# A second score quad ahead of a branch, and low-rank factors moved to the preamble, in a fused attention and feed-forward kernel

**Trace summary.** One profiled execution on the slowest core, in us unless ns is written; L12 is line 12 of the kernel. 1 busy time (PEld: TensorE's weight loads), 2 busy tenths in 40 slices (PEclk: granted clock), 3 DMA queues, 4 the chain that ended last, 5 costly groups with the idle time before them and its releaser, 6 DMA issues.

```text
span 85.3 us, 1891 instructions; the slowest of 8 cores (84.6 to 85.3 us)
## 1 busy us (share of the span) xinstructions
PE 75.8 (89%) x782; PEld 35.5 (42%) x782; DVE 39.7 (47%) x116; ACT 68.7 (81%) x67; POOL 19.8 (23%) x40
## 2 busy tenths in 40 slices
PE   2977768599999999999989799999999999999960
PEld 1324312223233343232443355554555556567950
DVE  4888999999910000031030269510315606629650
ACT  1968608999999999999998899999998997901620
POOL 5567030082899991000000000000000000000030
PEclk9999999999999999999999999999999999999999
DMA  0948200288896975000000000000000000000004
GB/s 2 210 70 163 76 0 12 27 96 171 137 146 151 141 179 79 0 0 0 4 8 0 0 0 0 8 0 0 0 8 0 0 0 0 8 0 0 0 0 123
DMA packets 3803, 3.87 MB, mean 45 GB/s; under 512 B 1472, under 2 KB 2896, under 8 KB 3792
## 3 DMA queue, kind: packets, MB, share of 16 engines
q1 hardware_dynamic: 3360, 3.39, 21.7%
q10 hardware_dynamic: 432, 0.33, 1.9%
HBM read 1.09 MB, written 0.26 MB: 16 GB/s over the span
## 4 chain that ended last, share of the span: by engine, by line
PE 73%; ACT 7%; DVE 7%; DMA 5%; issue 3%; POOL 2%; SPq 0%; DVEq 0%; ACTq 0%
PE psum L622 34%; PE psum L603 14%; PE psum L544 9%; ACT E L480 7%; PE psum L674 5%; DMA X<-in_x 5%; PE psum L677 3%; POOL rstd L414 2%; PE psum L638 2%; PE psum L663 1%; DVE o_sb L994 1%; PE psum L652 1%; PE psum L670 1%; DVE XT L880 1%; DVE XN L820 1%
## 5 line engine op out<-in xcount | busy, mean ns | idle before, releaser
L480 ACT ACTIVATE E<-psum 128x1536 f32<-128x1536 f32 (+3 forms) x49 | 57.4, 1269 | 2.1 <-PE psum L603 1.7
L622 PE MATMUL psum<-E,V 128*32 128x256 f32 (+1 forms) x440 | 34.0, 421 | 0.6 <-DVE o_sb L994 0.5
L622 PEld LDWEIGHTS psum<-E,V 128*32 128x32 f32 x440 | 11.2, 109 | 14.1 <-issue 6.1
L603 PE MATMUL psum<-QT,KT 32*128 32x256 f32 (+1 forms) x160 | 15.7, 360 | 0.1
L603 PEld LDWEIGHTS psum<-QT,KT 32*128 32x128 f32 x160 | 8.4, 182 | 14.6 <-ACT E L480 8.4
L450 POOL TENSOR_TENSOR y<-projected,X 128x256 f32<-128x256 f32 x1 | 0.7, 721 | 49.3 <-ACT projected L492 49.3
L544 PE MATMUL psum<-Q_with_shift,K 32*128 32x512 f32 x56 | 8.0, 640 | 1.5 <-ACT E L480 1.2
L503 PE MATMUL psum<-warm 128*128 128x512 bf16 x17 | 5.9, 493 | 1.5 <-DVE warm L790 1.5
L1022 DVE COPY uT<-psum 16x512 f32<-16x512 f32 x1 | 0.7, 679 | 13.9 <-PE psum L646 13.9
L480 ACT ACTIVATE E<-psum,shift_all 128x512 f32<-128x512 f32 (+1 forms) x2 | 2.1, 1112 | 3.2 <-PE psum L709 3.2
L544 PEld LDWEIGHTS psum<-Q_with_shift,K 32*128 32x128 f32 x56 | 2.2, 182 | 5.4 <-ACT E L480 4.9
(11 more groups left out here) (113 smaller groups left out, 77.9 us busy)
## 6 DMA issues: line engine op xcount, KB each, us to landing
KT<-KS SPq DMA_DIRECT2D x6, 256.0 KB, 4.8
QT<-QS SPq DMA_DIRECT2D x6, 128.0 KB, 4.9
X<-in_x SPq DMA_DIRECT2D x2, 128.0 KB, 3.4
X<-in_x ACTq DMA_DIRECT2D x2, 128.0 KB, 3.6
w_fc<-in_L_ffn_w_fc SPq DMA_DIRECT2D x1, 256.0 KB, 4.2
w_proj<-in_L_ffn_w_proj SPq DMA_DIRECT2D x1, 256.0 KB, 4.6
out<-y SPq DMA_DIRECT2D x1, 128.0 KB, 1.8
out<-y SPq DMA_DIRECT2D x1, 64.0 KB, 1.7
```

Of the source, the lines that this page charges most:

```text
L480: nc.scalar.activation(E[:, at:at + banks, columns], scores[:, :, columns], ACT.Exp, bias=shift_all[:, 0:1] if n < UNSHIFTED else 0.0).the ...
L603: last = nc.tensor.matmul(bank(bank_of(s))[:, width * i:width * (i + 1)], KT[rows, g - 1, P * jt:P * (jt + 1)], QT[rows, g - 1, P * q[0]:P ...
L622: last = nc.tensor.matmul(o_bank[VW * h:VW * (h + 1), columns], V[:, jt, HG * g + h, :], E[:, at, width * i + of_unit.start:width * i + of ...
```

**Timings so far.**

| what | before |
|---|---|
| device time, median of 3 | 87.39 us (87.33 to 87.91) |
| span of the profiled execution, slowest of 8 cores | 85.3 us |
| spans of the eight cores | 84.6 to 85.3 us |
| granted TensorE clock, mean of the core shown | 1.000 |
| TensorE (PE) busy | 75.8 us (89%) |
| ScalarE (ACT) busy | 68.7 us (81%) |
| ACT busy, exponentials of L480 with three of its forms | 57.4 us |
| share of the chain of waits: PE / ACT / DVE | 73% / 7% / 7% |
| busy from 16.0 to 28.9 us: PE / ACT | 12.59 / 12.59 of 12.90 us |
| busy from 28.9 to 37.0 us: PE / ACT | 8.06 / 8.05 of 8.10 us |
| busy from 37.0 to 47.6 us: PE / ACT | 9.80 / 10.29 of 10.60 us |
| busy from 47.6 to 76.0 us: PE / ACT | 28.29 / 25.59 of 28.40 us |

**Computes.**

```python
def attn(inputs, rotation_params, entangle_params):
    x = inputs.reshape(B, T, 16, 8).transpose(0, 2, 1, 3)
    q = x * rotation_params[None, :, None, :]
    k = x * entangle_params[None, :, None, :]
    w = softmax(einsum('bhid,bhjd->bhij', q, k) / sqrt(8), axis=-1)
    return einsum('bhij,bhjd->bhid', w, x).transpose(0, 2, 1, 3).reshape(B, T, 128)

def bitlinear(x, w_latent):
    scale = clip(mean(abs(w_latent), axis=1, keepdims=True), 1e-05, None)
    tern = clip(round(w_latent / scale), -1.0, 1.0)
    return x @ (tern * scale).T

def ffn(x, fast_b, w_fc, w_proj, u, v, gate):
    h = bitlinear(x, w_fc) + gate * (x @ v.T @ fast_b.T @ u.T)
    r = maximum(h, 0.0)
    return bitlinear(r * r, w_proj)

x = x + attn(layernorm(x), ...)
x = x + ffn(layernorm(x), ...)
```

**Change tried.** TensorE now scores the first two quads with the unshifted queries before the branch: the second goes between the load of the flag and the branch. The load no longer asserts the flag's range. The small matmul that used to release ScalarE after the branch is gone; a semaphore raised after the branch (`s_clear`) does this. The exponentials of both quads now add the shift as their bias. The transposes of `u` and the product of `fast_b` and `v` run in the preamble, in banks 3 and 5, and ScalarE copies both out ahead of its first exponential. In the loop one step makes the low-rank product, at unit 4, and one copy reads it. The five later warm-up matmuls are gone, and the pieces of the first heads' values product are spread anew.

```diff
--- before.py
+++ after.py
@@ -54,7 +54,6 @@
 SHIFT_LIMIT = 40.0
 FETCH_BLOCK = 256
 CLEARED_BY_DVE = 3
-LOW_RANK_PARTS = [slice(0, HC // 2), slice(HC // 2, HC)]
 
 
 ALL = range(OT)
@@ -137,22 +136,23 @@
                for i, jt in enumerate(tiles) for h in range(HG)})
 
 
-UNSHIFTED = len(first_runs(0))
+AHEAD = 2
+UNSHIFTED = FIRST_EXPS[AHEAD]
 
 
 OUT_AT = [12, 23]
-LOW_RANK_AT = [4, 6, 8, 9]
+LOW_RANK_AT = 4
 
 
 
 PIECES = [(0, None)] + [(jt, half) for jt in range(1, TILES) for half in range(QN)]
-BEHIND_TILE = [0, 1, 1, 2, 1, 2, 2]
-BEHIND_FIRST_UNIT, BEHIND_RING = 1, 2
-BEHIND_UNIT = {0: 2, 2: 1}
+BEHIND_TILE = [0, 1, 2, 1, 2, 2, 0]
+BEHIND_FIRST_UNIT, BEHIND_RING = 4, 2
+BEHIND_UNIT = {0: 1}
 W_AT = [16, 20]
 FFN_T_AT = 25
 FFN_H_AT = [27, 29]
-WARM_UP = [12, 2, 1, 2]
+WARM_UP = [12]
 
 
 def build(nc, x_in, rot, ent, fast_b, w_fc, w_proj, u_in, v_in, gate, out):
@@ -175,6 +175,7 @@
         rows_ps = [bank(4), bank(5)]
         sums_ps = aux_ps[:, 0:TILES * H]
         bounds_ps = aux_ps[:, P:2 * P]
+        u_ps, fbv_ps = bank(3)[0:RANK, :], rows_ps[1][0:RANK, 0:C]
 
         tail_h = [bank(c)[:, 0:QW] for c in range(HC)]
         tail_att, tail_t = bank(HC), bank(HC + 1)[:, 0:QW]
@@ -281,6 +282,7 @@
         s_vone = sem("s_values_ones")
         s_v = [sem(f"s_values{g}") for g in range(GROUPS)]
         s_lt = sem("s_low_rank_product")
+        s_factors = sem("s_low_rank_factors_copied")
         s_lr = sem("s_low_rank_copied")
 
         s_S = sem("s_scores")
@@ -313,6 +315,7 @@
         c_add = sem("c_attention_added")
         m_max = sem("m_maxima")
         m_made, m_read = sem("m_made"), sem("m_read")
+        s_clear, m_rescored = sem("s_tiles_ahead_may_be_read"), sem("m_tiles_ahead_scored_again")
 
         block = ctx.enter_context(nc.Block())
 
@@ -472,7 +475,14 @@
                 nc.scalar.activation(squares[:, OWN * i:OWN * (i + 1)], rows_ps[i], ACT.Square).then_inc(s_sq, 1)
             nc.scalar.copy(XT[:, OWN:T], rows_ps[1]).then_inc(s_xc[1], 1)
 
+            act.wait_ge(s_lt, 1)
+            nc.scalar.copy(uT[:, :], u_ps).then_inc(s_factors, 1)
+            act.wait_ge(s_lt, 2)
+            act.wait_ge(s_lw, 32)
+            nc.scalar.activation(fbv[:, :], fbv_ps, ACT.Copy, scale=gate_c[:, 0:1]).then_inc(s_factors, 1)
+
             act.wait_ge(s_bias, 1)
+            act.wait_ge(s_clear, 1)
             for n, (first, banks, at, columns, scored) in enumerate(EXPS):
 
                 act.wait_ge(s_S, scored)
@@ -527,7 +537,11 @@
 
             transpose_rows(0)
             transpose_rows(1)
-            warm_up(WARM_UP[1], bank(1))
+
+            pe.wait_ge(s_fbu, 32)
+            for c in range(HC):
+                last = nc.tensor.transpose(u_ps[:, P * c:P * (c + 1)], u_sb[:, c, :], ident[:, :])
+            last.then_inc(s_lt, 1)
 
             pe.wait_ge(s_hw, 1)
             pe.wait_ge(s_sq, 2)
@@ -545,12 +559,14 @@
                                             start=True, stop=True, tile_position=(QUAD_ROWS * h, 0))
                 return last
 
-            warm_up(WARM_UP[2], bank(1))
+            pe.wait_ge(s_lw, 32)
+            pe.wait_ge(s_xc[1], 1)
+            nc.tensor.matmul(fbv_ps, fbT[:, :], v_sb[:, :], start=True, stop=True).then_inc(s_lt, 1)
             pe.wait_ge(s_bound, 1)
             nc.tensor.matmul(bounds_ps, bounds[:, :].to_broadcast([P, P]), ident[:, :], start=True, stop=True).then_inc(s_bb, 1)
             pe.wait_ge(s_q0, 1)
             pe.wait_ge(s_k0, 1)
-            score_quad(0, Q0)
+            score_quad(0, Q0).then_inc(s_S, 1)
 
             def maxima():
 
@@ -565,7 +581,7 @@
 
 
                 pe.wait_ge(s_k0, 3)
-                pe.wait_ge(s_xc[1], 1)
+                pe.wait_ge(s_S, AHEAD)
                 for moved in s_moved:
                     pe.wait_ge(moved, 16 * 2 * GP)
                 for g in range(GROUPS):
@@ -638,19 +654,10 @@
                     last = nc.tensor.transpose(ps[:, P * t:P * (t + 1)], o_sb[r % 2][:, P * t:P * (t + 1)], ident[:, :])
                 last.then_inc(s_to, 1)
 
-            def low_rank_step(i):
-                take_aux((s_lr, 1 + i))
-                if i == 0:
-                    pe.wait_ge(s_fbu, 32)
-                    for c in range(HC):
-                        last = nc.tensor.transpose(aux_ps[0:RANK, P * c:P * (c + 1)], u_sb[:, c, :], ident[:, :])
-                elif i == 1:
-                    pe.wait_ge(s_lw, 32)
-                    last = nc.tensor.matmul(aux_ps[0:RANK, 0:C], fbT[:, :], v_sb[:, :], start=True, stop=True)
-                else:
-                    for c in range(HC)[LOW_RANK_PARTS[i - 2]]:
-                        last = nc.tensor.matmul(aux_ps[:, P * c:P * (c + 1)], uT[:, P * c:P * (c + 1)], fbv[:, :],
-                                                start=True, stop=True)
+            def low_rank_product():
+                take_aux((s_lr, 1))
+                for c in range(HC):
+                    last = nc.tensor.matmul(aux_ps[:, P * c:P * (c + 1)], uT[:, P * c:P * (c + 1)], fbv[:, :], start=True, stop=True)
                 last.then_inc(s_lt, 1)
 
             def transpose_weights(i):
@@ -683,8 +690,8 @@
                 last.then_inc(s_fc, 1)
 
             def other_work(n):
-                if n in LOW_RANK_AT:
-                    low_rank_step(LOW_RANK_AT.index(n))
+                if n == LOW_RANK_AT:
+                    low_rank_product()
                 if n in OUT_AT:
                     r = OUT_AT.index(n)
                     pe.wait_ge(s_ev, r + 1)
@@ -701,22 +708,24 @@
                     hidden_half(i, aux_ps)
 
             pe.wait_ge(s_flag, 1)
-            general = pe.value_load(flag[0:1, 0:1], min_val=0, max_val=1)
+            general = pe.value_load(flag[0:1, 0:1])
+
+            pe.wait_ge(s_k0, 2)
+            pe.wait_ge(s_xc[0], 1)
+            pe.wait_ge(s_xc[1], 1)
+            pe.wait_ge(s_factors, 2)
+            score_quad(1, Q0).then_inc(s_S, 1)
             with pe.If(general == 1):
                 maxima()
-                score_quad(0, Q0S)
-
-            nc.tensor.matmul(aux_ps[:, 0:P], warm[:, 0:P], warm[:, 0:P], start=True, stop=True).then_inc(s_S, 1)
-
-            pe.wait_ge(s_xc[0], 1)
-            pe.wait_ge(s_xc[1], 1)
-            warm_up(WARM_UP[3], rows_ps[0])
+                for jt in range(AHEAD):
+                    score_quad(jt, Q0S).then_inc(m_rescored, 1)
+                pe.wait_ge(m_rescored, AHEAD)
+            pe.sem_inc(s_clear, 1)
+
             pe.wait_ge(s_q0, 2)
-            for jt in range(TILES - 1):
-
-
-                if jt > 0:
-                    pe.wait_ge(s_E, FIRST_EXPS[jt] + 1)
+            for jt in range(AHEAD - 1, TILES - 1):
+
+                pe.wait_ge(s_E, FIRST_EXPS[jt] + 1)
                 if jt + 1 == OT:
                     pe.wait_ge(s_k0, 3)
                 score_quad(jt + 1, Q0S).then_inc(s_S, 1)
@@ -1017,20 +1026,13 @@
                                     else (late_channels(rows, where), late_channels(att, where)))
                     nc.vector.tensor_tensor(out=target, in0=target, in1=term, op=ALU.add).then_inc(done, 1)
 
-            def low_rank_factors():
-                dve.wait_ge(s_lt, 1)
-                nc.vector.tensor_copy(uT[:, :], aux_ps[0:RANK, :]).then_inc(s_lr, 1)
-                dve.wait_ge(s_lw, 32)
-                dve.wait_ge(s_lt, 2)
-                nc.vector.tensor_scalar(fbv[:, :], aux_ps[0:RANK, 0:C], gate_c[:, 0:1], None, ALU.mult).then_inc(s_lr, 1)
-                for i, part in enumerate(LOW_RANK_PARTS):
-                    dve.wait_ge(s_lt, 3 + i)
-                    nc.vector.tensor_copy(low_rank[:, part, :].rearrange("p t c -> p (t c)"),
-                                          aux_ps[:, C * part.start:C * part.stop]).then_inc(s_lr, 1)
+            def low_rank_copy():
+                dve.wait_ge(s_lt, 3)
+                nc.vector.tensor_copy(low_rank[:, :, :].rearrange("p t c -> p (t c)"), aux_ps).then_inc(s_lr, 1)
 
             def centre_weights():
                 dve.wait_ge(s_tern, 1)
-                dve.wait_ge(s_lr, 2 + len(LOW_RANK_PARTS))
+                dve.wait_ge(s_lr, 1)
                 wc = Chain(dve, c_centre)
 
                 wc.link(nc.vector.tensor_tensor(out=wfc[:, :, :], in0=wfc[:, :, :], in1=low_rank[:, :, :], op=ALU.add))
@@ -1071,7 +1073,7 @@
 
             row_magnitudes()
             weight_masks()
-            low_rank_factors()
+            low_rank_copy()
             evacuate(0)
             add_attention(0)
             centre_weights()
```

**Outcome.** The edit cost 0.54% of the run time.

| | before | after |
|---|---|---|
| device time, median of 20 runs | 87.28 us | 88.03 us |
| ratio after / before, 95% interval | | 1.0054 (1.0028 to 1.0079) |
| span of the profiled execution, slowest core | 85.3 us | 86.2 us |
| spans of the eight cores | 84.6 to 85.3 us | 83.9 to 86.2 us |
| mean granted TensorE clock by core | 0.995 to 1.000 | 1.000 on core 0, 0.978 to 0.980 on cores 1 to 6, 0.960 on core 7 |

A forecast was written before the change was run, and what follows sets the result against it. The prediction took TensorE and ScalarE in lockstep as the bound, ScalarE busy up to about 45 us and TensorE after. It summed 87.39 - 1.2 (loop) - 0.15 (first exponential) to about 86.0 us, range 85.1 to 87.1.

The forecast's parts named there:

- Having the second quad early buys nothing by itself: Ahead of the branch: ScalarE never waited for the second quad, so only the start of the first exponential counts.
- The replaced warm-ups cost nothing: In the preamble, transposes of u and the small product replace equally long warm-ups while TensorE waits for other engines: no cost.
- Shorter loop: In the loop, 1.3 us less on TensorE before 45 us, of which 1.2 us was counted as gain.
- the new spread of the values pieces: First heads' values product: pieces stay 15, one more ahead of the units, adding nothing to the sum.
- Start of the first exponential: At the branch, small matmul and assertion go, the second quad comes between load and branch: 0.1 to 0.2 us gain.
- The fear that the release would wait for the second quad: At the branch, the second quad may hold up the release, starting the first exponential 0.7 us later.
- The sum: Whole kernel: 87.39 - 1.2 (loop) - 0.15 (first exponential), about 86.0 us.
- The way to the other side: First exponential 0.7 us later, loop gives back only 0.5 us, slower cold TensorE after missing warm-ups: 87.8 us.

**Why the prediction was wrong.**

**The main cause.** A quad is the scores of one key tile for the first four heads; ScalarE takes their exponentials, and TensorE can score the third quad only when ScalarE has done its first three exponentials. The change moved the second quad out of this wait to a place ahead of the branch, and it took away two warm-ups (matmuls that compute nothing) and the small releasing matmul behind the branch. TensorE then rests 2.35 us between the second and the third quad (1.20 us before), its granted clock falls from 2.4 to 1.2 GHz on seven of eight cores in the profiled execution, on six of them behind this pause, and for some microseconds quads take 2.09 us instead of 1.14. ScalarE, which had been busy nearly all the time in this stage, waits 1.6 to 3.0 us for them on these six cores. With eight filler matmuls put into the pause the kernel took 85.91 us, 1.4 us less than before (87.28 us); without them it takes 88.03 us. The fallen clock thus costs 2.1 us by the medians (1.7 us by the ratios to the kernel before, 1.0054 and 0.9858) and eats the whole gain.

**"Having the second quad early buys nothing by itself": the step that failed.** The forecast priced the early quad at nothing, because ScalarE never waited for it, and left the two warm-ups behind the branch out of its sum. As far as the time that they occupy goes, that holds. It left out what they did for the clock: the third quad starts 2.65 us after the first exponential before and 2.84 us after the change, so doing the second quad earlier does not shorten that wait, it only empties it. With this part of the change alone, and the three warm-ups of the preamble kept, the kernel took 89.02 us, 1.7 us more than before, and the clock fell on six cores. How much of this the moved quad does, and how much the two warm-ups and the small matmul that go with it, no run separates.

**"The replaced warm-ups cost nothing": nearly right.** The transposes of u and the small product took the place of the three warm-ups of the preamble. With this part alone the kernel took 86.27 us, and most cores kept their clock; in each of its four runs one to three cores had a mean of 0.976 to 0.978, and in the profiled one ScalarE of such a core waited 0.72 us for the second quad. That some work had to stand there is shown by the kernel before without its five later warm-ups: it took 89.61 us, with a clock that fell at 10.3 to 12.0 us on all cores.

**Shorter loop: right in mechanism, over-sized.** Forecast was 1.2 us out of 1.3 us of TensorE work and waiting removed. Two of ScalarE's four waits for scores vanished, 0.30 and 0.53 us, and the stretch from the first exponential to the last three became 1.0 us shorter on the core that kept its clock. The low-rank part alone gave 87.28 - 86.27 = 1.0 us. The two later waits, 0.31 and 0.55 us, stayed: they lie behind 64 us, where TensorE is busy all the time and the change takes no work away. Ahead of them there was little more to win: from 30 to 45 us ScalarE of core 0 was busy 14.88 of 15 us before and 15.00 after. The forecast also said that the new spread of the values pieces puts one more ahead of the units; by the lists of the diff it is one fewer ahead of the first unit and two more by the time of the third. With the old spread the same two waits vanished, so this did not matter.

**Start of the first exponential: right, under-sized.** Forecast was 0.1 to 0.2 us. From the flag's write to the first exponential it was 1.75 us before and 1.46 us after (10.80 to 12.26 us), 0.29 us less; 10.80 is the end of this row:

```profile
10.66 0.14 DVE L906 TENSOR_SCALAR flag<-bound_of_scores 1x1 int32<-1x1 f32 x1
```

The fear that the release would wait for the second quad was wrong: the first exponential starts at 12.26 us, the quad ends at 12.75 us. The quad was issued ahead of the branch and ran beside it.

**The sum.** The two gains were forecast as 1.35 us together; the kernel with the pause filled gained 87.28 - 85.91 = 1.37 us. That they agree so closely is partly luck, since one was taken 0.2 us too large and the other 0.14 us too small. The sum was that of the filled kernel, with the clock left out of it.

**The way to the other side**, 87.8 us, lies near the 88.03 us that were measured, but its mechanism did not happen. It made the first exponential 0.7 us late, and it came 0.29 us sooner; it named a slower TensorE after the missing warm-ups only as an addition, and did not say where it would slow. The rows at hand said more: the timeline of the kernel before showed the rest of 1.20 us ahead of the third quad and the start of the second, and moving 1.1 us of work out of the same wait makes 2.3 us of it. That is the row to read before a matmul is moved or a warm-up removed.

The Trainium skill ("TensorE: Matmul & The Clock Gate", Part 1, "What's actually happening") describes two levels of TensorE's clock, full and half, and says that the chip judges activity in windows that run freely, not from the kernel's start. The rows here agree with the first: stretches wholly inside a low one read 0.50. The second would account for core 0, which kept its clock through the same pause of about 2.4 us after which core 7 had the low clock longer than the others; no run here shows the windows themselves.

**What to carry to other kernels.**

A matmul that looks useless or early can be what keeps TensorE's clock: before moving or deleting work, add up how long TensorE then rests around it, not only whether somebody waits for it. When work is pulled out of a wait whose end another engine sets, try filler matmuls in the hole, in a bank that is free there; here eight of them turned 88.03 us into 85.91 us. Read the granted clock of every core, since a fall can differ between cores of one execution and the slowest one sets the time.

**What the runs showed of the hardware that was not expected.**

- Behind a single rest of 2.3 to 2.4 us TensorE's clock fell from 2.4 to 1.2 GHz on most cores, but not on all: in the changed kernel core 0 rested 2.37 us and kept its clock.
- The fall can come after the rest. On core 3 of the changed kernel TensorE was at work again from 15.12 us, and the granted clock was still 1.00 up to 16 us, 0.70 from 16 to 17 us and 0.50 from 17 to 18 us.
- In the kernel before without its five later warm-ups the clock fell with no rest over 0.8 us on the core that was read (core 3), where TensorE had been busy 1.16 and then 1.52 us of two stretches of 2 us. It fell on all eight cores, at 10.3 to 12.0 us.
- A semaphore that TensorE's queue raises behind a branch was seen by ScalarE 0.49 us before the quad issued ahead of the branch had ended (12.26 against 12.75 us, an end that is modelled): here it did not wait for matmuls in flight.
- How often the preamble alone lets the clock go stays open. It did on core 1 of the changed kernel and on core 5 of the kernel with the low-rank part alone. That last kernel had one to three cores with a mean clock of 0.976 to 0.978 in each of its four runs, but only one of the four has a trace that shows where.
